# Graph aggregation and mixture-of-experts FFN: raw ring 7, high ring 5, low ring 4, one pair of expert gelu tiles split between its own tile and the raw ring, five of the six early expert groups at other ticks, skip rows of block 0 loaded before block 1

## The edit

`raw` grows from six to seven chunks and `a_hi` from four to five; `a_lo` stays at four and now has a wait of its own on TensorE. The two expert gelu tiles `eh` of 128 x 2048 become one (`eh0`), and the second lies in `raw`, for use after the adjacency; the tail's record slots there go from five to four. The `START` list loses tick 506 and gains tick 455. The load of block 0's skip rows, formerly behind the load of chunk 34, is put before that of chunk 32, with a wait for the last unit that used this buffer.

```diff
-RAW = 6
+RAW = 7
+RING_HI = 5
 RING = 4
...
-START = [391, 412, 436, 476, 498, 506, 516, 531, 539, 547, 555, 563,
+START = [391, 412, 436, 455, 476, 498, 516, 531, 539, 547, 555, 563,
          571, 579, 587, 595, 603, 611, 619, 627]
...
-R_SLOT = [g % 2 if g < TAIL_G else (2, 3, 4, 5, 6, 0, 1)[(g - TAIL_G) % 7] for g in range(NG)]
+R_SLOT = [g % 2 if g < TAIL_G else (2, 3, 4, 5, 0, 1)[(g - TAIL_G) % 6] for g in range(NG)]
+E_SLOT = [0 if g < TAIL_G else (1, 0)[(g - TAIL_G) % 2] for g in range(NG)]
...
-        a_hi = sb("a_hi", [P, RING, JB, BLOCK], F32R)
+        a_hi = sb("a_hi", [P, RING_HI, JB, BLOCK], F32R)
...
-        eh = sb("eh", [P, 2, HC, BLOCK])
+        eh0 = sb("eh0", [P, HC, BLOCK])
...
-        for _ in range(5):
+        for _ in range(4):
             recs.append(raw_flat[:, o:o + GT * REC].rearrange("p (k c) -> p k c", k=GT))
             o += GT * REC
...
+        o += GT * C
+        eh = [eh0[:], raw_flat[:, o:o + HC * BLOCK].rearrange("p (h n) -> p h n", h=HC)]
...
                 for t in range(n * CPU, (n + 1) * CPU):
                     load(t)
+            last = max(n for n in range(UNITS) if n % XB == 0)
+            sp.wait_ge(su_xn, (last + 1) * 2)
+            sp.wait_ge(su_xn_pool, (last + 1) * 2)
+            nc.sync.dma_start(xb[:, 0], x[:, 0]).then_inc(xs_in, 16)
 
             for t in range(CHUNKS, END):
                 if t < TICKS:
                     load(t)
-                if t == CHUNKS + CPU:
-                    sp.wait_ge(su_xn, UNITS * 2)
-                    sp.wait_ge(su_xn_pool, UNITS * 2)
-                    nc.sync.dma_start(xb[:, 0], x[:, 0]).then_inc(xs_in, 16)
...
                 act.wait_ge(raw_in[t % RAW], 16 * (t // RAW + 1))
-                if t >= CHUNKS + RING:
-                    act.wait_ge(adj_mm, t - RING + 1)
-                nc.scalar.activation(a_hi[:, t % RING], raw[:, t % RAW], ACT.Copy).then_inc(adj_hi, 1)
+                if t >= CHUNKS + RING_HI:
+                    act.wait_ge(adj_mm, t - RING_HI + 1)
+                nc.scalar.activation(a_hi[:, t % RING_HI], raw[:, t % RAW], ACT.Copy).then_inc(adj_hi, 1)
...
-                            if h == 0 and g >= 2:
-                                act.wait_ge(ex_y, (g - 1) * GT)
-                            nc.scalar.activation(eh[:, g % 2, h, :], hb[n % 2][:], ACT.Gelu, bias=b1c[:, h:h + 1]
+                            old = earlier(E_SLOT, g)
+                            if h == 0 and old is not None:
+                                act.wait_ge(ex_y, (old + 1) * GT)
+                            if h == 0 and E_SLOT[g]:
+                                act.wait_ge(adj_lo, TICKS - CHUNKS)
+                            nc.scalar.activation(eh[E_SLOT[g]][:, h, :], hb[n % 2][:], ACT.Gelu, bias=b1c[:, h:h + 1]
...
                 dve.wait_ge(adj_hi, t - CHUNKS + 1)
-                nc.vector.tensor_tensor(a_lo[:, t % RING], raw[:, t % RAW], a_hi[:, t % RING].bitcast(F32),
+                if t >= CHUNKS + RING:
+                    dve.wait_ge(adj_mm, t - RING + 1)
+                nc.vector.tensor_tensor(a_lo[:, t % RING], raw[:, t % RAW], a_hi[:, t % RING_HI].bitcast(F32),
                                         ALU.subtract).then_inc(adj_lo, 1)
```

More of the change, by code:

```diff
@@ L209, in build @@
         recs0 = sb("recs0", [P, 2, GT, REC])
-        w1_raw = eh[:, 0, 0, :]
-        low_f = eh[:, 1, 0, 0:P]
+        w1_raw = eh0[:, 0, :]
+        low_f = eh0[:, 1, 0:P]
         agg_t = tmp[:, 0, :]
@@ L227, in build @@
                 raw_flat[:, o:o + GT * C].rearrange("p (k c) -> p k c", c=C), xb[:, 0]]
-        assert o + GT * C <= RAW * JB * BLOCK
+        o += GT * C
+        eh = [eh0[:], raw_flat[:, o:o + HC * BLOCK].rearrange("p (h n) -> p h n", h=HC)]
+        assert o + HC * BLOCK <= RAW * JB * BLOCK
         h_t = [h_f[:, h, :] for h in range(HC - 1)] + [agg_t]
@@ L770, in products @@
                     j = c * JB + q
-                    for n, (wt, a) in enumerate(((xw_hi, a_hi), (xw_hi, a_lo), (xw_lo, a_hi))):
-                        mm = nc.tensor.matmul(agg[B % 2][:], wt[:, j, :], a[:, t % RING, q, :],
+                    hi, lo = a_hi[:, t % RING_HI, q, :], a_lo[:, t % RING, q, :]
+                    for n, (wt, a) in enumerate(((xw_hi, hi), (xw_hi, lo), (xw_lo, hi))):
+                        mm = nc.tensor.matmul(agg[B % 2][:], wt[:, j, :], a,
                                               start=(j == 0 and n == 0), stop=(j == TILES - 1 and n == 2))
@@ L882, in _ @@
                             for h in range(HC):
-                                mm = nc.tensor.matmul(yb[k % 2][:, 0:C], eh[:, g % 2, h, k * P:(k + 1) * P],
+                                mm = nc.tensor.matmul(yb[k % 2][:, 0:C], eh[E_SLOT[g]][:, h, k * P:(k + 1) * P],
                                                       wd[:, h, bass.ds(e, C)], start=(h == 0), stop=(h == HC - 1))
```

## The program it belongs to

```python
# x: 8192 x 128, adj: 8192 x 8192, W1: 128 x 512, Wg: 512 x 8, Wd: 8 x 512 x 128, all float32
def gnn(X, A, w, W_agg):
    s = sigmoid(w)[:, None]
    return s * relu((A @ X) @ W_agg) + (1.0 - s) * X
def ffn(x, W1, b1, Wg, bg, Wd, bd):
    H = gelu(x @ W1 + b1)                      # exact gelu
    probs = softmax(H @ Wg + bg)
    e = argmax(probs)                          # one of 8 experts for each row
    return probs[e] * (H @ Wd[e] + bd[e])
x = x + gnn(layernorm(x), adj, w, W_agg)
x = x + ffn(layernorm(x), W1, b1, Wg, bg, Wd, bd)
```

## The kernel as it stood

| | |
|---|---|
| time, median of 3 runs | 1040.2 us (1038.56 to 1040.35) |
| the profiled execution's own time | 1038.92 us |
| its span in the profile | 1037.1 us |
| TensorE busy | 988.3 us (95%) |
| VectorE busy | 778.4 us (75%) |
| ScalarE busy | 677.7 us (65%) |
| GpSimd busy | 296.8 us (29%) |
| mean DMA rate | 296 GB/s |

### Profiler output for the unedited kernel

How to read it: one execution, slowest core, us unless ns; L and a number is a source line. 1 busy time by engine, 2 the same in 40 slices (tenths; PEclk the granted TensorE clock), 3 DMA queues, 4 the chain that set the end, 5 groups by cost and what they waited for, 6 DMA issues and landing times.

```text
span 1037.1 us, 14914 instructions
## 1 busy us (share of the span) xinstructions
PE 988.3 (95%) x4704; PEld 761.7 (73%) x4704; DVE 778.4 (75%) x1375; ACT 677.7 (65%) x856; POOL 296.8 (29%) x278
## 2 busy tenths in 40 slices
PE   5979999999999999999999998999999999998996
PEld 2438777777777777777777775778887778787996
DVE  4748787878788888888888878786976978555443
ACT  1237868686868677777777774876767686644442
POOL 7951030403030302121121202051410404055565
PEclk9999999999999999999999999999999999999999
DMA  9999989898989897979898988998897989452520
GB/s 357 362 341 355 353 292 366 297 371 290 380 276 391 262 403 265 405 260 397 272 373 283 362 283 320 348 338 302 274 352 251 346 323 350 161 147 93 147 73 25
DMA packets 100382, 307.15 MB, mean 296 GB/s; under 512 B 14113, under 2 KB 26788, under 8 KB 100306
## 3 DMA queue, kind: packets, MB, share of 16 engines
q1 hardware_dynamic: 92160, 289.84, 77.9%
q0 software_dynamic: 6560, 16.08, 4.2%
q10 hardware_dynamic: 1586, 0.29, 0.2%
HBM read 290.87 MB, written 16.33 MB: 296 GB/s over the span
## 4 chain that ended last, share of the span: by engine, by line
PE 75%; DVE 15%; DMA 4%; ACT 2%; issue 2%; ACTq 1%; DVEq 0%; POOL 0%; SPq 0%; POOLq 0%
PE agg L772 50%; PE hb L803 9%; DVE a_lo L556 9%; PE yb L883 6%; PE agg L783 4%; DMA raw<-in_adj 3%; ACT a_hi L472 2%; PE hb L838 2%; PE tb L816 1%; PE tb L793 1%; PE lb L847 1%; DVE st L682 1%; DMA rows_i<-in_rowid 1%; DMA xb<-in_x 1%; DVE rec L678 1%
## 5 line engine op out<-in xcount | busy, mean ns | idle before, releaser
L556 DVE TENSOR_TENSOR a_lo<-raw,a_hi 128x1024 fp32r<-128x1024 f32 x480 | 578.7, 1220 | 145.7 <-ACT a_hi L472 143.5
L472 ACT ACTIVATE a_hi<-raw 128x1024 fp32r<-128x1024 f32 x480 | 505.8, 1060 | 186.2 <-PE agg L772 113.1
L772 PE MATMUL agg<-a_hi,xw_hi 128*128 128x512 f32 x960 | 393.2, 410 | 24.9 <-DVE a_lo L556 24.7
L772 PE MATMUL agg<-a_lo,xw_hi 128*128 128x512 f32 x960 | 379.6, 395 | 0.0
L772 PE MATMUL agg<-a_hi,xw_lo 128*128 128x512 f32 x960 | 379.3, 395 | 0.0
L772 PEld LDWEIGHTS agg<-a_hi,xw_hi 128*128 128x128 f32 x960 | 180.7, 188 | 96.1 <-DVE a_lo L556 48.5
L772 PEld LDWEIGHTS agg<-a_hi,xw_lo 128*128 128x128 f32 x960 | 180.6, 188 | 44.2
L772 PEld LDWEIGHTS agg<-a_lo,xw_hi 128*128 128x128 f32 x960 | 180.9, 188 | 36.6 <-issue 0.2
L431 POOL TENSOR_TENSOR veps<-mv,eps 128x4 f32<-128x4 f32 x16 | 16.4, 1025 | 611.2 <-DVE mv L687 611.2
L446 POOL DMA_INDIRECT records<-rec,pos_b x64 | 114.1, 1783 | 24.5 <-issue 17.4
L548 ACT ACTIVATE eh<-hb,b1c 128x512 f32<-128x512 f32 x80 | 54.4, 687 | 54.7 <-PE hb L803 33.3
(11 more groups left out here) (129 smaller groups left out, 704.9 us busy)
## 6 DMA issues: line engine op xcount, KB each, us to landing
raw<-in_adj SPq DMA_DIRECT2D x512, 512.0 KB, 5.3
xb<-in_x SPq DMA_DIRECT2D x22, 256.0 KB, 6.5
recs<-records SPq DMA_DIRECT2D x40, 132.0 KB, 4.2
raw<-records SPq DMA_DIRECT2D x40, 132.0 KB, 2.4
recs<-in_x SPq DMA_DIRECT2D x10, 256.0 KB, 6.0
records<-zrec SPq DMA_DIRECT2D x16, 132.0 KB, 2.6
wd<-in_Wd POOLq DMA_DIRECT2D x4, 512.0 KB, 12.9
records<-rec,pos_b POOLq DMA_INDIRECT x64
```

Source lines behind the costliest of these rows:

```text
L472: nc.scalar.activation(a_hi[:, t % RING], raw[:, t % RAW], ACT.Copy).then_inc(adj_hi, 1)
L556: nc.vector.tensor_tensor(a_lo[:, t % RING], raw[:, t % RAW], a_hi[:, t % RING].bitcast(F32), ALU.subtract).then_inc(adj_lo, 1)
L772: mm = nc.tensor.matmul(agg[B % 2][:], wt[:, j, :], a[:, t % RING, q, :], start=(j == 0 and n == 0), stop=(j == TILES - 1 and n == 2))
```

## On the chip

Change in run time: -0.28%.

| | before | after |
|---|---|---|
| median of 7 runs | 1039.8 us (1037.8 to 1040.8) | 1036.6 us (1035.1 to 1037.1) |
| profiled execution, its span | 1038.9 us, 1037.1 us | 1036.95 us, 1035.1 us |
| TensorE busy | 988.3 us | 989.3 us |

The ratio is 0.9972, 95% interval 0.9960 to 0.9985: a gain of 2.9 us, between 1.6 and 4.2 us. Forecast were 7 us. Measurements of one kernel differ by up to 7 us from run to run, so terms of 1 or 2 us are read from traces, and times decide only with their intervals.

The account below looks back on a forecast made before the run. From 76 us on TensorE was taken to bound the kernel. The sum was 1040.2 - 7 (skip rows) - 1.5 (rings) + 1.5 (moved group) = 1033 us, 8 times in 10 between 1027.5 and 1037.5 us.

Parts of the forecast that it names:

- The stall at the end of block 0: Around 70 to 81 us: earlier skip rows remove TensorE's 6.9 us idle and the half clock; at most 9, taken 7 us.
- The load's move: End of block 0: the change sends the skip rows' load about nine chunk-times earlier, ahead of chunks waiting for the ring.
- The rings: Whole adjacency phase: larger rings let ScalarE run one chunk further ahead, little to win in the steady phase; 1.5 us gained.
- The stall at 620 us: 620 to 630 us, 2 us of idle TensorE: SyncE waits for VectorE's table work, which a longer ring doesn't move.
- The moved group: Tick 506 to an earlier place: about 4 us of TensorE work enters the saturated phase, tail shortens less; 1.5 us lost.
- Four record slots instead of five: In the tail: costs nothing, as each slot is free about 20 ticks before its use.

## Looking back

### Why the prediction was wrong in its sizes, though right in its direction

The prediction was 1033 us (1027.5 to 1037.5): 7 us gained by the earlier skip rows, 1.5 us by the rings, 1.5 us lost by the moved expert group. Measured were 1036.6 us, a gain of 2.9 us (1.6 to 4.2). The main cause of the gain is the seventh chunk in the raw ring: with the old ticks, the old place of the skip rows' load and a high ring of four, it makes the kernel 4.5 us faster (2.8 to 6.0). The skip rows' load moved alone gives 1.7 us (0.5 to 2.8), and together with both rings 4.9 us (3.2 to 6.5). What the whole change has less than these 4.9 us is charged to the moved group, by the traces.

**The stall at the end of block 0: mechanism right, size wrong. This is the step that failed.** I expected that with the skip rows there in time both the idle stretch of TensorE and the half clock behind it go, and, as TensorE then meets chunks that are only arriving, I took 7 us of at most 9. The long wait for the skip rows did vanish, and with it the half clock of 0.50 at 78 us. Tick 33 came 8.2 us earlier, but tick 40 only 3.8 us, and just 1.3 us with the load moved alone, where two executions of the same start differ by 1.1 us. The chunks set the pace there: GpSimd's 2.6 MB of expert weights and biases were being loaded at the same time, took half of the DMA rate (49.6% of DMA time against 50.9% for the chunks from 65 to 80 us), and let a chunk land only every 2.5 us. In the kernel before, the stall for the skip rows hid this shortage: while TensorE stood still, chunks 34 and 35 landed (69.5 and 75.5 us) and it started again with both in stock. With the weights put off to later blocks the changed kernel had 9.0 us of lead at tick 40, kept it until the moved group, and took 1030.75 us (ratio 0.9933, 0.9915 to 0.9952). So moving the skip rows' load was worth 1.7 us and not 7; of the 9.0 us of lead, 5.2 came only when the weights were out of the way. The DMA rate of 398 to 415 GB/s in that stretch was the warning; I didn't ask whose bytes they were. The profile's page had it: four loads of 512 KB for `wd`, with a median of 12.9 us from issue to landing.

The load's move was mis-sized too: I wrote about nine chunk-times, and it was sent 6.4 us earlier (56.8 instead of 63.2 us), under four of the 1.7 us at which chunks were issued. That was enough, as the rows landed at 62.5 us. One question stays open: the skip rows' load itself, sent beside the weights, took 9.8 us to land, and sent ahead of them 5.7 us. How much of the old stall would go with the weights' move alone, in the kernel before, was not measured.

**The rings: size wrong, 4 us and not 1.5.** I judged them by the steady phase, where they do little: TensorE was busy 274.6 of 280 us before and 274.5 after. Their value comes before the shortage. In block 0 TensorE is the slow one, busy for 36.00 of 36 us in the kernel before:

```profile
core 0: us, PE busy (x) PEld busy (x) DVE busy (x) ACT busy (x) POOL busy (x), PEclk, DMA share, GB/s
20.00:56.00 36.00, 36.00 (x85) 15.87 (x84) 26.96 (x131) 7.10 (x13) 33.99 (x45) 1.00 1.00 368
```

SyncE issues a chunk every 1.7 us, as slots come free, so every slot is filled or being filled when the weights start at 62.5 us. One more slot lets each chunk go out about one tick earlier (chunk 34 at 61.4 instead of 62.7 us), so one more is ahead of the weights. The skip rows' load, which follows chunk 34, profits as well: with the seventh slot alone it landed at 68.7 instead of 73.0 us. From the end of block 0's products to tick 40 TensorE was idle for 3.2 us instead of 6.9, and the clock stood at 0.50 for 3.4 us instead of 6.8. Chunk 38 landed at 82.7 us before and at 78.9 us with the seventh slot alone. Two executions of the same start differ there by about 1 us (81.7 us with only the ticks changed; 80.1 us with both rings), so the 3.8 us are not all the slot's. A second part, about 1 us, came in blocks 8 to 10: from the copy of block 7 to that of block 10 the kernels with seven slots took 159.7 us, those with six 160.5 to 161.0 us, and the chain of work that ended last before runs there through chunk loads of 7.3 and 7.4 us, at 518 and 575 us. That the start makes up most of the 4.5 us is read from traces; that the slot does is shown by the run.

**The stall at 620 us isn't moved by a longer ring: right.** From the copy of block 10 to that of block 11 the kernel before took 59.4 us and the changed one 59.2 us. SyncE's wait for `fill`, VectorE's table work, was 5.8 us before and 8.1 us after.

**The moved group: direction right by the traces, cost mis-sized.** I put 4 us of work into the saturated phase. One group's second product (32 matmul records, 16 of which take 1.79 us in the chain before) and three hidden steps of 0.70 us are 5.7 us, and from the copy of block 13 to that of block 15 the kernels with tick 455 take 124.1 to 124.3 us, those with tick 506 118.1 to 119.6. TensorE had nothing idle there to take it: busy 55.92 of 56 us before from 846 to 902 us. The tail gave 2.4 to 2.7 us back, as forecast (2.5), and 4.3 us where the weights came later. The times don't show this cost of about 3 us: in the changed kernel the old ticks gain 2 us with overlapping intervals, and the ticks changed alone measure 0.9998 (0.9983 to 1.0013), which in the kernel before leaves no room for more than 1.4 us. The net cost stays open; in the changed kernel it can be anything from 0 to about 4 us.

**Four record slots instead of five: right.** In the kernels with four slots and tick 506 the stretch from the last copy to the end takes 130.0 to 130.4 us, before the change 130.0 us (907.1 to 1037.1).

### What to carry to other kernels

When a stall is to be removed next to a saturated DMA, list every queue that moves bytes there before pricing it: the stall may only be the visible part of a shortage, and moving a bulk load that nobody needs for hundreds of microseconds can be worth more than moving the load that is waited for (here about 4 us on top of the other changes, against 1.7 us). A deeper ring should be priced at the place where a fast supply turns scarce, since there each slot sends one more load ahead of the shortage, and not by the steady phase. Work moved from a tail with gaps into a saturated phase cost that phase its full length in the traces here (5.6 to 5.8 us), so count its instructions.

### What the runs showed of the hardware that was not expected

- A load queue of GpSimd and one of SyncE shared the DMA engines evenly (49.6 and 50.9% of DMA time from 65 to 80 us); SyncE's chunks of 512 KB landed one every 2.5 us, and one every 1.2 to 1.3 us once the weights were in. With GpSimd's queue at 4.5% the chunks had 94.2%.
- The same setup code reaches the same tick up to 1.1 us apart in two executions (low half of tick 40 at 88.0 and 86.9 us), which is as much as some of the effects studied here.
- With less work in the tail the half clock came once more. From 910 to 920 us TensorE's granted clock, first before, then after:

```profile
910.00:920.00 10.00, 8.90 (x64) 7.29 (x63) 8.31 (x34) 4.34 (x9) 4.94 (x6) 1.00 0.54 147
```

```profile
910.00:920.00 10.00, 8.13 (x50) 6.95 (x49) 7.67 (x32) 2.64 (x7) 5.02 (x6) 0.83 0.50 143
```

  The changed kernel has 3.4 us at half speed from 915.4 us on, behind 1.8 us of idle TensorE at 912 us. The two other kernels with tick 455 have them too (with the ticks alone at 918.2 us, with the weights later at 909.2 us), each behind 1.8 us of idle TensorE; the five kernels with tick 506 have idle stretches of at most 0.8 us there and keep the full clock.
